# A second attention whose GpSimd and VectorE orders are rearranged, and a last layer whose bias and output scaling change engines

## The edit

In the second attention, GpSimd waits at the start of block n for the update of block n-2 and then adds beta to block n-1, before the keys; its gathers are split in twos and sixes around the normalization, `gp_residual` goes ahead of the larger part of them, `gp_y` ahead of what is left and `gp_last_rstd` to the end. VectorE starts the reciprocal and the first half of the queries before the last layer's shift, and does `dve_shift` after the first split of the queries instead of before the third division. ScalarE's normalizations for the last layer come a chunk later, behind the squares.

In the last layer the bias is divided by the output scale once, on one partition of GpSimd, and kept as three bf16 pieces in rows 0, 32 and 64 of a tile; a third matmul per tile adds them in PSUM. The rounded values are written as bf16, transposed as bf16 into one bank per block and copied out by one ScalarE operation. ScalarE instead of VectorE turns the products into z, with the scale alone, and VectorE instead of GpSimd adds z to x.

```diff
@@ -1925,12 +1925,12 @@
                     act_exp(act, n, c + 1)
                 elif n < LAST:
                     act_exp(act, n + 1, 0)
-                if n > 2 and c in (0, 2):
-                    act_last_norm(act, n - 3, c // 2)
                 if n < LAST and c in (1, 2):
                     act_squares(act, n + 1, c - 1)
                 if n < LAST and c == 3:
                     act_unit_queries(act, n + 1)
+                if n > 2 and c in (1, 3):
+                    act_last_norm(act, n - 3, c // 2)
                 if c == 4:
                     act_raw(act, n, 0)
                 if n < LAST and c in (4, 5):
@@ -2032,12 +2032,12 @@
 
         def dve_block(dve, n):
             nxt, nxt2, prv, prv2, prv3 = n < LAST, n + 1 < LAST, n > 0, n > 1, n > 2
-            if prv3:
-                dve_last_shift(dve, n - 3)
             if prv:
                 dve_inverse_sums(dve, n - 1)
             if nxt:
                 dve_queries(dve, n + 1, 0)
+            if prv3:
+                dve_last_shift(dve, n - 3)
             if nxt2:
                 dve_combine(dve, n + 2, 0)
...
@@ -2052,12 +2052,13 @@
                 dve_divide(dve, n - 1, 1)
             if prv2:
                 dve_last_stats(dve, n - 2)
-            if nxt2:
-                dve_shift(dve, n + 2)
             if prv:
                 dve_divide(dve, n - 1, 2)
             if nxt:
                 dve_split(dve, n + 1, 1, 0, qT[(n + 1) % 2])
+            if nxt2:
+                dve_shift(dve, n + 2)
+            if nxt:
                 dve_split(dve, n + 1, 1, 1, qT[(n + 1) % 2])
             if prv3:
                 dve_last_max(dve, n - 3)
...
@@ -2121,28 +2121,34 @@
             inverse_std(gp, g, f_rstd, f_mean_var[:, :, 1], s["f_eps"], n + 1, s["f_rstd"])
 
         def gp_block(gp, n):
-            nxt, nxt2, prv, prv2 = n < LAST, n + 1 < LAST, n > 0, n > 1
+            nxt, nxt2, nxt3, prv, prv2 = n < LAST, n + 1 < LAST, n + 3 <= LAST, n > 0, n > 1
+            turn = nxt and n % BPB == BPB - 1
+            if prv2:
+                gp.wait_ge(s["x_done"], n - 1)
+            if prv:
+                gp_beta(gp, n - 1)
             if n % BPB == 0 and n:
                 gp.wait_ge(s["score_mm"], NC3 * n)
                 gp_keys(gp, n // BPB, 1)
-            if prv:
-                gp_beta(gp, n - 1)
             if nxt:
                 gp_root(gp, n + 1)
-            if nxt and n % BPB == BPB - 1:
+            if turn:
                 gp.wait_ge(s["score_mm"], NC3 * n + C3)
                 gp_keys(gp, n // BPB + 1, 0)
-            if n + 3 <= LAST:
-                gp_gather(gp, n + 3, range(0, 1))
+            elif nxt3:
+                gp_gather(gp, n + 3, 0, 2)
             if nxt2:
                 gp_ln(gp, n + 2)
-            if n + 3 <= LAST:
-                gp_gather(gp, n + 3, range(1, TOP_K))
+            if prv:
+                gp_residual(gp, n)
+            if nxt3:
+                gp_gather(gp, n + 3, 0 if turn else 2, 6 if turn else TOP_K * TJ)
+            if prv:
+                gp_y(gp, n - 1)
+            if nxt3 and turn:
+                gp_gather(gp, n + 3, 6)
             if prv2:
                 gp_last_rstd(gp, n - 2)
-            if prv:
-                gp_residual(gp, n)
-                gp_y(gp, n - 1)
 
         with nc.Block() as block:
...
@@ -2243,25 +2249,34 @@
                     pe_outputs(pe, LAST, a)
 
 
+BIAS_AT = (0, 32, 64)
+BIAS_END = BIAS_AT[-1] + 1
+
+
 def quantized_ffn(nc, g, w, out):
 
     with ExitStack() as ctx:
         sb = lambda name, shape, dt: ctx.enter_context(nc.sbuf_tensor(name, shape, dt))
         pb = lambda name: ctx.enter_context(nc.psum_tensor(name, [P, 512], F32))
-        bias = sb("ffn_bias", [P, D], F32)
+        bias, part = sb("ffn_bias", [1, D], F32), sb("ffn_bias_part", [1, D], F32)
+        piece = [sb(f"ffn_bias_piece{i}", [1, D], BF16) for i in range(len(BIAS_AT))]
+        bias_rows, minus_one = sb("ffn_bias_rows", [BIAS_END, D], BF16), sb("ffn_minus_one", [BIAS_END, P], BF16)
+        ident = sb("ffn_ident", [P, P], BF16)
         amax, limit, scale_row = ffn_scale_buffers(sb, "x")
         scales, dequant = sb("scales", [P, 2], F32), sb("dequant", [P, 1], F32)
         floor = sb("floor", [P, 1], F32)
         v = [sb(f"ffn_v{s}", [P, TJ, D], F32) for s in range(3)]
         e = [sb(f"ffn_e{s}", [P, TJ, D], F32) for s in range(2)]
...
             @block.sync
...
+                gp.memset(bias_rows[:, :], 0.0).then_inc(s["rows_zero"], 1)
+                gp.memset(minus_one[:, :], -1.0).then_inc(s["ones_out"], 1)
+                gp.wait_ge(s["bias_in"], 16)
+                gp.wait_ge(s["rows_zero"], 1)
+                gp.wait_ge(s["limit_done"], 7)
+                gp.tensor_scalar(part[:, :], bias[:, :], scales[0:1, 0:1], g["ffn_w_scales"][0:1, 0:1], ALU.mult, ALU.mult).then_inc(s["part_step"], 1)
+                for n, at in enumerate(BIAS_AT):
+                    step(3 * n + 1)
+                    gp.tensor_copy(piece[n][:, :], part[:, :]).then_inc(s["part_step"], 1)
+                    step(3 * n + 2)
+                    gp.tensor_copy(bias_rows[at:at + 1, :], piece[n][:, :]).then_inc(s["part_step"], 1)
+                    if n + 1 < len(BIAS_AT):
+                        gp.tensor_tensor(part[:, :], part[:, :], piece[n][:, :], ALU.subtract).then_inc(s["part_step"], 1)
 
             @block.scalar
             def _(act):
                 def scaled(n):
                     if n >= 3:
-                        act.wait_ge(s["tr_mm"], DC * (n - 2))
+                        act.wait_ge(s["q_ready"], n - 2)
                     act.activation(values(v[n % 3]), x_values(g["xf"], n), ACT.Copy, scale=scales[:, 0:1]).then_inc(s["v_ready"], 1)
 
...
@@ -2294,22 +2323,34 @@
                     act.activation(values(e[n % 2]), values(e[n % 2]), ACT.Relu, scale=ROUND_AT, bias=floor[:, 0:1]).then_inc(s["m_ready"], 1)
 
                 def copy_qT(n):
+                    act.wait_ge(s["tr_mm"], n + 1)
                     if n >= 2:
                         act.wait_ge(s["mm"], 2 * n - 2)
-                    for dc in range(DC):
-                        act.wait_ge(s["tr_mm"], DC * n + dc + 1)
-                        act.activation(qT[n % 2][:, dc, :], tr[dc][:, :], ACT.Copy).then_inc(s["qT_out"], 1)
-
+                    act.activation(qT[n % 2][:, :, :, :], tr[n % 2][:, :, :, :], ACT.Copy).then_inc(s["qT_out"], 1)
+
+                def finish(n):
+                    if n >= 2:
+                        act.wait_ge(s["x_done"], n - 1)
+                    for a in range(2):
+                        act.wait_ge(s["mm"], 2 * n + a + 1)
+                        act.activation(z[n % 2][:, 2 * a:2 * a + 2, :].rearrange("p j d -> p (j d)"), acc[2 * (n % 2) + a][:, :],
+                                       ACT.Copy, scale=dequant[:, 0:1]).then_inc(s["z_out"], 1)
+
+                act.activation(ident[:, :], g["ident"][:, :], ACT.Copy).then_inc(s["ident_out"], 1)
+                act.wait_ge(s["limit_done"], 7)
+                scaled(0)
+                scaled(1)
+                round_at(0)
                 act.wait_ge(s["limit_done"], 8)
-                scaled(0)
-                round_at(0)
-                scaled(1)
-                for n in range(NBLK):
+                for n in range(NBLK + 1):
                     if n + 1 < NBLK:
                         round_at(n + 1)
                     if n + 2 < NBLK:
                         scaled(n + 2)
-                    copy_qT(n)
+                    if n < NBLK:
+                        copy_qT(n)
+                    if n:
+                        finish(n - 1)
 
             @block.vector
...
@@ -2333,36 +2373,26 @@
 
                 def rounded(n):
                     dve.wait_ge(s["m_ready"], n + 1)
-                    dve.scalar_tensor_tensor(values(v[n % 3]), values(e[n % 2]), ROUND_AT * FP8_MIN_NORMAL, values(v[n % 3]),
-                                             ALU.add, ALU.add).then_inc(s["t_done"], 1)
+                    dve.scalar_tensor_tensor(values(v[n % 3]), values(e[n % 2]), ROUND_AT * FP8_MIN_NORMAL, values(v[n % 3]), ALU.add, ALU.add).then_inc(s["t_done"], 1)
                     dve.wait_ge(s["t_done"], n + 1)
-                    dve.scalar_tensor_tensor(values(v[n % 3]), values(e[n % 2]), ROUND_AT * FP8_MIN_NORMAL, values(v[n % 3]),
+                    if n >= 2:
+                        dve.wait_ge(s["tr_mm"], n - 1)
+                    dve.scalar_tensor_tensor(values(q[n % 2]), values(e[n % 2]), ROUND_AT * FP8_MIN_NORMAL, values(v[n % 3]),
                                              ALU.add, ALU.subtract).then_inc(s["q_ready"], 1)
 
-                def finish(n):
-                    if n >= 2:
-                        dve.wait_ge(s["x_done"], n - 1)
-                    for a in range(2):
-                        dve.wait_ge(s["mm"], 2 * n + a + 1)
-                        for b in range(2):
```

(77 more changed lines are left out.)

## The program it belongs to

```python
# third sublayer, per token: q, k normalized; 16 heads of 16
Qp = query @ Wq + bq
K = _l2norm(key @ Wk + bk); V = value @ Wv + bv; Q = _l2norm(Qp)
attn = softmax(scores * SCALE); out = out @ Wo + bo
x = out + Qp
return (x - mu) / sqrt(var + LN_EPS) * ln_gamma + ln_beta

# fourth sublayer
x_fp8, x_scale = quant_fp8(x2d)          # one scale for the whole of x
acc = x_fp8 @ w_fp8.T
out2d = (acc * (x_scale * w_scale) + bias).astype(bfloat16)

x = x + _L1_xattn_ref(_layernorm(x), ctx_768, ctx_768, ...)
x = x + _L1_ffn_ref(_layernorm(x), L1_ffn_weight, L1_ffn_bias)
```

## Baseline

| | |
|---|---|
| median of 3 runs (lowest to highest) | 1111.58 us (1111.31 to 1115.03) |
| profiled execution: its own time, its span | 1118.64 us, 1116.8 us |
| busy over the span: PE, DVE, ACT, POOL | 84%, 71%, 48%, 35% |
| starts of the first and the last of the updates of blocks 0 to 7 | 822.5 and 1044.5 us: 31.7 us a block (over 7) |
| 885 to 917 us: PE, DVE, ACT, POOL busy of 32 us; granted PE clock | 28.96, 26.93, 15.82, 17.46; 0.97 |
| 917 to 949 us: the same | 30.65, 27.78, 18.21, 17.34; 1.00 |
| 1045 to 1117 us: the same, of 72 us | 31.34, 54.14, 28.55, 20.99; 0.50 |
| last layer: reduction of the maximum begins, first scaling, last add to x ends | 1053.82, 1056.61, 1109.84 us |
| last layer: first rounding operations of two successive blocks begin | 1076.51 and 1083.00 us |

### Its profile

How to read it: one execution, slowest core, us unless ns; L and a number is a source line. 1 busy time by engine, 2 the same in 40 slices (tenths; PEclk the granted TensorE clock), 3 DMA queues, 4 the chain that set the end, 5 groups by cost and what they waited for, 6 DMA issues and landing times. The chain is left out here.

```text
span 1116.8 us, 17792 instructions
## 1 busy us (share of the span) xinstructions
PE 937.9 (84%) x5479; PEld 776.5 (70%) x5479; DVE 795.3 (71%) x1838; ACT 536.7 (48%) x1471; POOL 393.6 (35%) x418
## 2 busy tenths in 40 slices
PE   5999999999997999989999975337979889996254
PEld 5899999999996888878999965224445545543143
DVE  6788788788875678766777765333488688777497
ACT  4676566665664554424444431025545465642252
POOL 3243234243343365450000012464455665222024
PEclk9899999999999899999999996558899899997555
DMA  9999910000000343223344332120001110000012
GB/s 304 286 304 301 301 49 0 0 0 0 0 1 29 95 132 114 92 75 105 119 121 127 119 112 44 54 58 24 28 25 38 38 38 1 0 1 1 5 56 95
DMA packets 52758, 91.97 MB, mean 82 GB/s; under 512 B 5350, under 2 KB 27726, under 8 KB 52686
## 3 DMA queue, kind: packets, MB, share of 16 engines
q1 hardware_dynamic: 46542, 74.29, 22.2%
q0 software_dynamic: 6144, 16.79, 4.7%
HBM read 34.69 MB, written 56.36 MB: 82 GB/s over the span
## 5 line engine op out<-in xcount | busy, mean ns | idle before, releaser
L462 POOL TENSOR_TENSOR prob<-prob,row_inv 128x462 f32<-128x462 f32 (+1 forms) x96 | 83.6, 874 | 184.9 <-DVE row_inv L623 184.9
L794 PE MATMUL acc<-u,probT 128*128 128x256 f32 (+1 forms) x960 | 133.5, 289 | 0.9 <-DVE u L635 0.9
L522 ACT ACTIVATE prob<-score,neg_max 128x77 f32<-128x77 f32 x512 | 120.6, 348 | 13.2 <-DVE neg_max L617 12.9
L748 PE MATMUL score<-m,xnT 128*128 128x462 f32 (+1 forms) x576 | 124.8, 355 | 0.0
L794 PEld LDWEIGHTS acc<-u,probT 128*128 128x128 f32 (+1 forms) x960 | 119.4, 189 | 1.9 <-DVE u L635 1.4
L748 PEld LDWEIGHTS score<-m,xnT 128*128 128x128 f32 x576 | 97.7, 191 | 6.3
L1057 PE MATMUL py<-w1T,hidT 128*128 x426 | 92.6, 353 | 0.0
L1324 POOL DMA_INDIRECT dispatched<-xn,slots x64 | 68.7, 1073 | 61.0 <-DVEq L1189 43.9
L512 ACT ACTIVATE probT<-tr 128x512 fp32r<-128x512 f32 (+1 forms) x96 | 51.5, 541 | 68.7 <-PE tr L734 68.5
L1835 PE MATMUL score<-qT,kbd 128*128 128x512 f32 (+1 forms) x240 | 80.2, 444 | 2.1 <-ACT prob L1903 2.1
L2084 POOL DMA_INDIRECT routed<-dispatched,slots x64 | 62.4, 975 | 40.8 <-SPq L2147 22.9
(11 more groups left out here) (323 smaller groups left out, 2273.9 us busy)
## 6 DMA issues: line engine op xcount, KB each, us to landing
dispatched<-zeros SPq DMA_DIRECT2D x1, 33664.0 KB, 118.6
xn<-dispatched SPq DMA_DIRECT2D x71, 128.0 KB, 2.1
dispatched<-hid SPq DMA_DIRECT2D x71, 128.0 KB, 1.7
out<-x_res SPq DMA_DIRECT2D x8, 512.0 KB, 2.6
x_res<-in_x SPq DMA_DIRECT2D x1, 3072.0 KB, 15.2
w_stage<-in_L_ffn_W SPq DMA_DIRECT2D x8, 384.0 KB
w_stage<-in_L_ffn_Ws SPq DMA_DIRECT2D x3, 384.0 KB
x_res<-in_x SPq DMA_DIRECT2D x2, 512.0 KB, 10.1
```

The costliest lines, as they stand in the source:

```text
L462: gp.tensor_tensor(pr, pr, row_inv[t % 2][:, heads(k)].unsqueeze(2).to_broadcast([P, BANK_HEADS[k], KEYS]), ALU.mult).then_inc(prob_ready, 1)
L522: last = act.activation(prob[t % 2][:, h * KEYS:(h + 1) * KEYS], score_of(t, k)[:, n * KEYS:(n + 1) * KEYS], ACT.Exp, bias=neg_max[t % 2][ ...
L748: last = pe.matmul(score_of(t, k)[:, 0:BANK_HEADS[k] * KEYS], xnT[blk][i][:, dc, j * P:(j + 1) * P], m[w][:, dc, cols(k)], start=(n == 0 a ...
L794: last = pe.matmul(acc[t % 2][:, 0:D], probT[t % 2][i][0:rows, c, :], u[k][0:rows, c, :], start=(c == 0 and q == 0), stop=(c == KCH - 1 an ...
```

## Expected

TensorE was taken to set the pace in the second attention, where its stalls could be won, and VectorE in the last layer. 1111.6 - 14 - 12 gave about 1086 us, with 1075 to 1098 in 8 cases of 10.

## Measured

New time over old: 0.965, so faster.

| | before | changed |
|---|---|---|
| median (lowest to highest), 4 runs each | 1113.3 us (1111.31 to 1115.1) | 1074.47 us (1070.65 to 1077.59) |
| ratio, 95% interval | | 0.965 (0.9611 to 0.9689) |
| profiled execution: time, span | 1118.64, 1116.8 us | 1073.48, 1071.6 us |
| PE, DVE, ACT, POOL busy over the span | 84%, 71%, 48%, 35% | 86%, 71%, 51%, 36% |
| first gather of the second attention begins | 709.7 us | 703.4 us |

The two profiled executions differ by 45.2 us: 6.3 us before the first gather, 25.9 us in the second attention (344.1 us before, 318.2 after), 13.0 us in the last layer.

The account below looks back on a forecast made before the run.

Parts of the forecast that it names:

- the two stalls that it named: Second attention, each block: TensorE idles 3.48 us while VectorE's shift waits for rstd; the update takes 6.05 us.
- the attention term: Second attention, where TensorE sets the pace: its stalls can be won, 14 us in all.
- I count 2 us in each of 7 blocks, 14 us: Second attention: VectorE gets about 4 us a block back, TensorE uses only what it idled, 2 us a block.
- Part of it turns into other waits: Second attention: part of TensorE's won idle time becomes other waits, so 2 us a block are counted.
- GpSimd beside VectorE: Second attention: the update's four operations, 0.48 us each undisturbed, take 6.05 us beside GpSimd's keys and beta.
- The last layer: the sum: Last layer: 4.9 us a block expected with handoffs; 1.6 us won 7 times and 1 us at the tail, about 12 us.
- Its terms for VectorE: Last layer: of 6.49 us a block, rounding falls 3.07 to 1.14, z leaves, a 1.1 us add comes; about 4.1 left.
- the third matmul per tile fits beside that even at half clock: Last layer, TensorE: the added bias matmul fits beside the expected 4.9 us a block, even at half clock.
- ScalarE's 4.6 us: Last layer, each block: two ScalarE operations of 1.14 us, the copy and two outputs of at most 0.6 us each.
- The strongest slower way: GpSimd's wait and later gathers lengthen blocks 2 us, ScalarE and bias undo the last layer's gain: about 1118 us; slower 0.03.

## Afterwards

### Why the prediction was wrong

It said 1086 us, 1075 to 1098; measured were 1074.5, 38.8 us under before instead of 26. The direction was right, and so were the two stalls that it named. The size of the attention term was not.

**The step that failed: "I count 2 us in each of 7 blocks, 14 us".** That was the gain of the second attention, 14 of the 26 us. The attention part alone took 26.5 us off the kernel, and from the first to the last scores TensorE needed 228 us instead of 254. The main cause of the outcome is that TensorE's stalls there went almost whole: its waits for operands fell from 23.6 to 5.1 us, and its busy time, with the same matmuls, by 7.6 us more. Three things were wrong in the count.

First, the budget of stalls was guessed and not read. The trace of before lists 23.6 us of TensorE's waits in this stretch. The prediction took a stall of 3.5 us and an update of 6.05 us as those of every block. There were only three waits of 2.9 to 3.5 us, but twenty more of at most 1.6 us, and half of those went too; and the update took 6.05 us in three blocks, 3.8 in four and 1.67 in the last, so that VectorE got back 2.7 us a block and not 4. In sum 18.5 us came from waits, not 14.

Second, a long wait costs TensorE more than itself. Around two of the three long ones its granted clock was 0.50, for 13.6 us in all (1.2 instead of 2.4 GHz); in the changed kernel no window from 760 to 984 us is below 1.00. The estimate from the windows puts 5.9 us of TensorE's busy time on these two falls. That is read from rows; no run changed the clock alone, and about 2 of the 7.6 us are not explained by it.

Third, GpSimd's new order of work had no term of its own; the prediction named it only as what brings rstd two gathers earlier. With that order, but the shift and beta back at the places that the prediction blamed, the stretch of the scores got 20.4 us shorter and the kernel 1.75% (ratio 0.9825, 0.9794 to 0.9857). That run kept the new places of the last layer's shift and normalization as well; these were worth 3 us in the one pair of profiles that differs in them alone. At most two gathers instead of four ahead of the normalization bring rstd about when VectorE asks for it: VectorE's shift waited 3.0 us for rstd there and 15.8 us before. The last layer's rstd, now made between the update's rstd and beta, keeps beta away from the update, whose operations took 480 ns each, as in the whole change. Which part of the order is worth how much was not tried.

The shift's move alone gave 7.3 us, beta's alone 8.1, both without the order 19.6, which is already 5.6 us more than the 14 forecast. In the full change, taking the shift's move back costs 3.5 us and taking beta's back nothing, held against profiles whose clock was as long at 0.50 where the scores begin (8.5 us instead of 3, which goes with 1.7 us). So these are three ways to the same waits, and their gains can't be added.

**"Part of it turns into other waits": right for a part of the change, wrong for the whole.** With the shift moved alone, 11.0 us of waits for the queries' split went and 5.3 us came back at the splits of xn, since the update was still slow. With all three in place waits of 1.3 us came back, all for the softmax's exponentials on ScalarE.

**GpSimd beside VectorE: right.** Where the update took 6.05 us for its four operations it now takes 1.67. The Trainium skill says (SBUF — State Buffer, Who interferes with whom) that a VectorE instruction with two SBUF inputs and a GpSimd instruction that reads SBUF contend for a lock, and that one with at most one SBUF input is not touched outside VectorE's two-port modes. The trace agrees with both: three of the update's operations took 1.61, 1.61 and 2.59 us beside the keys and beta instead of 0.47 us, each of them ending 0.3 us after one of GpSimd's, and the reciprocal beside beta took 3.35 us, as before without it (3.34).

**The last layer: the sum right, two steps in it wrong, so part of it is luck.** 12 us were forecast, 13.0 measured in the profiles and 12.3 by the kernel with that part alone. The rounding operation fell from 3.07 to 1.15 us and blocks came every 4.6 us, where the prediction had 4.9. Its terms for VectorE, though, don't add up: 6.49 less 1.93 for the rounding and 1.9 for z, with 1.1 for the add, is 3.8 us and not the 4.1 that it states; the four operations measured 0.78, 1.26, 1.24 and 1.22, or 4.5 us. And "the third matmul per tile fits beside that even at half clock" is not so. TensorE was granted a mean of 0.64 in the stage, its transposes and products stood on the chain, and leaving the bias matmul out took 1.7 us off the stage, though not visibly off the kernel's time. The period was set by a loop through all three engines, and not by ScalarE's 4.6 us: scaling before the rounding step, the add before the exponent, and z one turn later cut it, and the stage went from 50.1 to 45.2 us. The add's move from GpSimd to VectorE was worth little by itself: with the add alone back on GpSimd the stage took 52.6 us, and only one rounding operation in eight was long again. So the fall from 3.07 to 1.15 us is not owed to that move alone; what else keeps the two apart was not tried.

**The strongest slower way** was that GpSimd's wait for the update and its later gathers make each block 2 us longer. It did not come. With the wait taken away again and beta back behind the keys, the scores took 229.6 us, which is what the whole new attention takes when its start has a long stretch at half clock (229.5), so the wait itself cost nothing that shows.

**The range** was too narrow at the fast end: beside the last layer's 12 us its low end left 25 us for the attention, which is little more than the listed waits alone, with nothing for the half clock around them.

### What to carry to other kernels

Where one engine sets the pace, read the sum of its waits over the whole stage, not one block's longest: that is the budget, and long waits (2.3 to 3.5 us here) can cost some matmul time around them as well. Look at what the third engine does ahead of a value that two others wait for; the order of an engine that is busy for less than half of the stage (120.6 of 254 us here) can be worth as much as moving the operations that seem slow. Changes that shorten the same waits by different ways don't add up, so price them as one, and find each one's worth by taking it out as well as by putting it in alone. Before you believe a difference of 2 us between two profiles of such a stage, compare how long the clock was low where it begins.

### What the runs showed of the hardware

A VectorE operation on 128 x 4 values (0.15 us by itself) took 1.31 us beside GpSimd's keys and 2.34 us beside its residual, each time up to the end of GpSimd's operation: it is the place and not the size that such an operation is to be priced by. Of three waits of 2.9 to 3.5 us in the kernel before, two came with a fall of the granted clock to 0.50 and one did not, so that an equal wait had two prices in one execution. It changes between executions too: in the run with the old attention and the new last layer, the wait of 2.85 us had no fall, and the two of 3.47 us had one each. Over all profiles of the attention experiments, seven of ten waits of 2.8 to 3.5 us came with a fall; of three waits of 2.3 to 2.7 us one did. And where the scores begin the clock was at 0.50 for 2.3 to 3.8 us or for 8.5 to 8.6 us with the same attention code; with as much waiting, the stage took about 1.7 us more in the second case.
